# Key sums of an attention softmax added one head at a time, in place of two heads at once

**Profile.** One profiled execution on the slowest core, in us unless ns is written; L12 is line 12 of the kernel. 1 busy time (PEld: TensorE's weight loads), 2 busy tenths in 40 slices (PEclk: granted clock), 3 DMA queues, 4 the chain that ended last, 5 costly groups with the idle time before them and its releaser, 6 DMA issues.

```text
span 2191.0 us, 45802 instructions
## 1 busy us (share of the span) xinstructions
PE 2096.0 (96%) x15502; PEld 1386.2 (63%) x15502; DVE 1687.5 (77%) x5875; ACT 1238.2 (57%) x2562; POOL 752.2 (34%) x1068
## 2 busy tenths in 40 slices
PE   6999999999999999999999999999999999999988
PEld 4676665757566676666757566676665757566554
DVE  7597786868778697786978878697786978878554
ACT  2546466574646646466574656646466574656634
POOL 4624243351424424243351424424243351424300
PEclk9999999999999999999999999999999999999988
DMA  5221212102121121222202121121212102121000
GB/s 161 64 57 27 70 45 62 41 19 71 39 65 42 27 71 27 64 51 52 50 20 71 38 65 41 29 71 27 68 46 56 47 20 71 38 60 46 7 11 7
DMA packets 86025, 106.52 MB, mean 49 GB/s; under 512 B 13728, under 2 KB 44192, under 8 KB 85664
## 3 DMA queue, kind: packets, MB, share of 16 engines
q1 hardware_dynamic: 84176, 101.31, 18.9%
q10 hardware_dynamic: 1616, 2.28, 0.3%
HBM read 13.36 MB, written 4.19 MB: 8 GB/s over the span
## 4 chain that ended last, share of the span: by engine, by line
PE 74%; DVE 13%; issue 5%; ACT 4%; SPq 2%; DMA 2%; DVEq 0%; POOL 0%; ACTq 0%; PEldq 0%; POOLq 0%
PE bank L1077 12%; PE bank L1026 7%; PE bank L991 7%; PE bank L1179 6%; PE bank L1027 6%; PE bank L1129 5%; PE bank L1004 4%; PE bank L1041 3%; DVE bank L785 3%; PE bank L910 3%; PE bank L912 2%; PE bank L911 2%; PE bank L1062 2%; DVE xn L727 2%; PE bank L1091 2%
## 5 line engine op out<-in xcount | busy, mean ns | idle before, releaser
L785 DVE CUSTOM_DVE_ANT_0 bank<-bank,res,s_null 128x384 f32<-128x384 f32 (+3 forms) x1024 | 519.2, 552 | 48.1 <-PE bank L991 42.6
L785 DVE CUSTOM_DVE_ANT_0 bank<-bank,res 128x512 f32<-128x512 f32 (+3 forms) x1024 | 469.2, 526 | 64.3 <-PE bank L1004 62.7
L555 ACT ACTIVATE probs<-bank 128x384 f32<-128x384 f32 (+1 forms) x768 | 366.0, 532 | 193.1 <-PE bank L1027 190.6
L567 ACT ACTIVATE probs<-bank 128x384 f32<-128x384 f32 (+1 forms) x768 | 340.2, 536 | 93.2 <-PE bank L1041 91.3
L446 POOL TENSOR_SCALAR_AFFINE_SELECT probs<-probs 128x256 f32<-128x256 f32 x512 | 196.0, 411 | 550.0 <-ACT probs L555 550.0
L1026 PE MATMUL bank<-q_two,k_lead 128*128 128x256 f32 (+2 forms) x1024 | 331.3, 339 | 3.1 <-DMA q_max<-max_t 1.3
L1077 PE MATMUL bank<-probs,v 128*64 128x512 f32 (+3 forms) x2048 | 328.4, 444 | 1.9 <-POOL probs L446 1.7
L991 PE MATMUL bank<-k_lead,q_two 128*128 128x256 f32 (+2 forms) x1024 | 293.8, 355 | 22.1 <-DMA q_max<-q_max 5.3
L1027 PE MATMUL bank<-q_max,k_rest 128*128 128x256 f32 (+2 forms) x1024 | 312.1, 323 | 0.0
L785 DVE DVE_READ_ACCUMULATOR2_ANT rowmax<- 128x1 f32 x2048 | 289.0, 141 | 0.3
L459 POOL TENSOR_TENSOR key_sum<-key_sum,probs 128x512 f32<-128x512 f32 (+1 forms) x256 | 257.6, 1006 | 20.1
(11 more groups left out here) (152 smaller groups left out, 3208.9 us busy)
## 6 DMA issues: line engine op xcount, KB each, us to landing
q_two<-q_max SPq DMA_DIRECT2D x256, 128.0 KB, 2.3
q_two<-q_rest SPq DMA_DIRECT2D x256, 128.0 KB, 2.3
q_max<-q_max SPq DMA_DIRECT2D x128, 128.0 KB, 2.3
x_t<-x_dram SPq DMA_DIRECT2D x32, 256.0 KB, 3.1
q_max<-max_t SPq DMA_DIRECT2D x256, 4.0 KB
out<-x_t SPq DMA_DIRECT2D x16, 256.0 KB, 2.5
q_st<-max_t SPq DMA_DIRECT2D x128, 8.0 KB
probs<-stg_dram SPq DMA_DIRECT2D x1, 1536.0 KB, 12.3
```

What stands on the lines that cost most here:

```text
L555: nc.scalar.activation(probs[0][:, h % GH, a:b], ps[:, 0:b - a], ACT.Exp, scale=float(D0) ** -0.5).then_inc(drained(stp), 1)
L567: nc.scalar.activation(probs[1][:, j, a:b], ps[:, 0:b - a], ACT.Exp, scale=float(D1) ** -0.5).then_inc(drained(name), 1)
L785: last = v.tensor_tensor_reduce(ps[:, at:at + w], ps[:, at:at + w], R("maskq")[:, T - w:T], 1.0, s_null[:, h, qb:qb + 1] if layer == 0 els ...
```

**Old kernel.**

- median of 3 executions: 2194.01 us (2192.8 to 2201.23)
- the profiled execution: 2192.73 us, of which the span is 2191.0 us
- mean granted TensorE clock: 0.992 of full speed
- busy: TensorE matmul, VectorE, ScalarE, GpSimd: 2096.0, 1687.5, 1238.2, 752.2 us
- chain that ended last, by engine: TensorE 74%, VectorE 13%, issue 5%, ScalarE 4%, GpSimd 0%
- L459, all adds: 384 instructions, 493.3 us (235.7 + 257.6)
- L446, triangles: 512 instructions, 196.0 us

**Reference program.**

```python
xn = _layernorm(x, axis=-1)
q = (xn @ Wq).reshape(b, n, 16, 64).transpose(0, 2, 1, 3) * 64 ** -0.5
kv = concatenate([broadcast(null_kv), xn @ Wkv], axis=1)
sim = einsum('bhid,bjd->bhij', q, kv)            # causal mask on sim
attn = softmax(sim, axis=-1)
out = einsum('bhij,bjd->bhid', attn, kv) ; s = out @ Wout
x = x + s * silu(ffn(xn))                        # then layer 1, of the same build
```

**Modification.**

`add_keys` loops over the two heads and issues the three adds for each head by itself; each add covers half as many elements, and there are six for three. The semaphore counts are adapted.

```diff
-        keys_added = counting("keys_added", 3 * H // 2)
+        keys_added = counting("keys_added", 3 * H)
...
             def add_keys(i, h):
 
-                pr, total = probs[0][:, (h - 1) % GH:h % GH + 1, :], key_sum[:, (h - 1) % (2 * GH):h % (2 * GH) + 1, :]
                 if h % GH == 1 and (i >= 1 or h >= 2 * GH):
                     pool.wait_ge(probs_used, count(i, probs_used, h // GH - 1))
                 pool.wait_ge(selected, count(i, selected, h + 1))
-                for n, (kb, wide) in enumerate(((1, 384), (2, 256), (3, 128))):
-                    at = KOFF[kb]
-                    if n >= 1:
-                        pool.wait_ge(keys_added, count(i, keys_added, 3 * (h // 2) + n))
-                    nc.gpsimd.tensor_tensor(total[:, :, 384 - wide:384], (pr[:, :, P:T] if n == 0 else total[:, :, 384 - wide:384]),
-                                            pr[:, :, at:at + wide], ALU.add).then_inc(keys_added, 1)
+                for head in (h - 1, h):
+                    pr, total = probs[0][:, head % GH, :], key_sum[:, head % (2 * GH), :]
+                    for n, (kb, wide) in enumerate(((1, 384), (2, 256), (3, 128))):
+                        at = KOFF[kb]
+                        if n >= 1:
+                            pool.wait_ge(keys_added, count(i, keys_added, 3 * head + n))
+                        nc.gpsimd.tensor_tensor(total[:, 384 - wide:384], (pr[:, P:T] if n == 0 else total[:, 384 - wide:384]),
+                                                pr[:, at:at + wide], ALU.add).then_inc(keys_added, 1)
...
-                    pe.wait_ge(keys_added, count(i, keys_added, 3 * GH // 2 * (g + 1)))
+                    pe.wait_ge(keys_added, count(i, keys_added, 3 * GH * (g + 1)))
```

**Outcome.** About level: a run takes 0.47% less time than it did.

With the key sums added one head at a time the kernel takes 2186.45 us (median of 10 executions, 2185.02 to 2190.64), beside 2195.72 us of the kernel before (10 executions, 2192.75 to 2203.66). The ratio is 0.9953 with a 95% interval of 0.9939 to 0.9967: a gain of 0.3 to 0.6%. The profiled execution took 2185.66 us, with a span of 2183.9 us for 2191.0. The lines of the program from the adds on have moved down by one, so L727 is now L728, and L1091 is L1092.

The account below looks back on a forecast made before the run. The prediction took TensorE, its matmuls busy 96% of the span, to bound the kernel. It summed -12 us at xn, +7 at the first denominators and about 1 in the first image to about -5: 2189 us, range 2179 to 2202.

Parts of the forecast that it names:

- TensorE bounds the kernel: Whole kernel: TensorE's matmuls are busy 96% of the span, GpSimd 34%, so the split counts only where TensorE waits.
- 100 us more busy: GpSimd: adds one head at a time make it 100 us busier in all, most of it falling into 1,439 us idle.
- 0.8 us a pair: GpSimd's adds for two heads: 4.4 us for 3.85, with gaps between dependent adds about 0.8 us more.
- The durations of the halved adds: GpSimd's adds for one head: 1010, 730 and 460 ns, from about 2.15 ns an element and 185 ns fixed.
- xn would end about 0.8 us sooner: Second layer's xn on VectorE: with an add of 1.01 us in front, TensorE gets most of it, 15 times, -12 us.
- the first denominators would come 0.45 us later: First group's denominator: of 0.8 us longer adds some 0.45 us reach TensorE, about 15 times, +7 us.
- About 1 us more in the first image: First image: a loss of about 1 us, added to the sum with no source given.
- The sum: Whole kernel: -12 + 7 and about 1 us more in the first image, given as about -5 us.
- about -5 us: Whole kernel: the net change forecast, a small gain inside half a per cent, with 2189 us as the time.
- The side: Whole kernel: a small net gain, faster rather than slower; slower by over 0.5% was given 0.1.
- The bound of half a per cent: Whole kernel: the time stays within 0.5%, chance 0.7; faster by over 0.5% was given 0.2.
- The way to the other side: Second layer's xn: it ends no sooner and the denominators' delay stays, 2202 us; slower by over 0.5% given 0.1.

**Why the prediction was right, and where its terms were off.**

The main cause of the outcome: in each of 15 images VectorE's normalisation of the second layer (xn, four instructions of 128x128) runs beside GpSimd's adds for the first pair of heads of the next image, its last instruction is held until the running add ends, and TensorE stands for it. The add that it meets was 1.85 us long and is 1.05 us now, so TensorE starts 0.8 us sooner in each image, 12.8 us in all. Against that stand 5.8 us which the longer adds of the second pair of heads cost at the first group's denominators (matmuls that sum the adds' result and wait for all the adds of four heads). With the first pair split alone the kernel took 2180.4 us, with only the other seven pairs split 2200.97 us, beside 2195.47 us for the kernel before: the gain sits in one pair, the loss in the others.

- That TensorE bounds the kernel, and that the longer adds on GpSimd would mostly vanish in its idle time: right. The span fell while GpSimd's busy time rose from 752.2 to 815.3 us. The "100 us more busy" was too much, since the 0.8 us a pair counted gaps between dependent adds, in which the engine is not busy; the instructions alone are 0.55 us a pair longer (4408 for 3853 ns), and with the gaps a pair is 0.65 us longer.
- The durations of the halved adds, from a line through three sizes (185 ns and about 2.15 ns an element): 1010, 730 and 460 ns forecast, 1011, 735 and 458 measured, and a piece of 192 elements took 600 ns for an estimate of 598.
- That xn would end about 0.8 us sooner and TensorE get nearly all of it, 12 us: right in cause and size (0.80 us in the image that was read, 12.8 us over 15). Cutting the add in four, to 0.60 us each, gave 19.0 us there and 2175.78 us in all, and letting it run only after xn gave 23.5 us there and 2170.61 us in all: the shorter the instruction that VectorE meets, the larger the gain. The last xn instruction took 1.83 us beside an add of 1.85 us, and 1.03 us after the split, beside an add of 1.05 us. The Trainium skill, "SBUF — State Buffer", section "Who interferes with whom", says that VectorE in its two-port mode and GpSimd share a pair of ports and that whoever issues first holds it for its whole instruction, while the other waits. The traces agree in who waits and for how long; in which mode xn runs they do not show.
- That the first denominators would come 0.45 us later, 7 us in all: right in cause, a little too large. It was 0.38 us an image, 5.8 us. The term that was mis-sized is the longer adds: from its first add to its last the second pair took 4.01 us before (1074.60 to 1078.61, in the lines below) and 4.66 us after (1069.64 to 1074.30), 0.65 us more and not 0.8. The slack was not the whole 0.41 us between the last add and the matmul either, since 0.14 us of it is still there when TensorE waits: 0.65 less 0.27 is the 0.38 measured.

```profile
1074.60 1.84 POOL L459 TENSOR_TENSOR key_sum<-probs 128x768 f32<-128x768 f32 x1
1076.52 2.09 POOL L459 TENSOR_TENSOR key_sum<-key_sum,probs 128x512 f32<-128x512 f32 x2
```

- "About 1 us more in the first image": this step failed. The term stood in the sum without a source. TensorE did wait longer for a zeroing there (2.29 us for 1.69), but in the first image VectorE also has one-time conversions to do, which meet the same adds, and the prediction had no term for them. They gained: one of them took 1.87 us beside an add of 1.82 us and 0.32 us after the split, the next 1.38 and then 0.38 us, and the row maxima that TensorE needs next were ready at 52.30 us in place of 55.13. Against it TensorE waited for the key sums of the first three groups (0.65, 0.83 and 1.06 us), and when the second image's steady part began the two had cancelled (0.04 us).
- The sum: -12 + 7 + 1 is -4 us, which from 2194.01 us gives 2190; the "about -5 us" and 2189 us match the sum without its last term. In the traces it is -7.1 us, from 1.2 us less loss at the denominators, 0.8 more at xn, 1.0 less in the first image, and -0.1 from places outside the sum. The medians differ by 9.3 us, and the ratio's interval holds 7 to 13 us, so the gain forecast is about half of the measured one. The side held. The bound of half a per cent held for the median ratio alone (0.47%), and its interval reaches to 0.61%. Of the 9.3 us some 2 are not in the comparison of traces: the execution of the kernel before that was traced lies 3 us under its median, and that of the kernel after 0.8 us under its own.
- The way to the other side, that xn would not end sooner because twice as many instructions take VectorE's place as often: it did not happen where TensorE waits, since there only the last xn instruction meets an add (in one image the last two). With four pieces for one, all back to back, xn ended 0.08 us after the first piece. It does happen in part at the first layer's xn, where each of the four instructions now meets an add: they take 2.87 us together for 3.09. TensorE does not wait for them, and the prediction did not consider them.

The share of the chain misleads here. GpSimd went from 0% to 5% of the chain that ended last while the kernel got faster. As soon as TensorE waits 0.3 us for the last add, the chain runs back through all the adds of the pair, nearly 5 us of them; its cost is the 0.38 us that TensorE was late.

**What to carry to other kernels.**

An engine that is idle two thirds of the time can still set the pace: look at which instruction of another engine takes its normal length in one place and several times that elsewhere (332 ns at best and 1832 ns at worst here), and at what ran beside it. The remedy is to shorten or move the one long instruction that a critical one meets, not all of its kind: splitting one pair of eight was worth 14.4 us of span (12.7 of them at xn), splitting the other seven cost 6.4, and moving the adds behind xn with no split at all was worth 21.9. Before splitting anything, look for the consumer with the least slack (0.27 us here, at the first denominators), because three extra instructions made the adds ahead of it 0.65 us longer.

**What the runs showed of the hardware that was not expected.**

The holding goes both ways. Timeline of the first image of the kernel before and, in the second fence, of the kernel after:

```profile
48.59 2.39 POOL L446 TENSOR_SCALAR_AFFINE_SELECT probs<-probs 128x256 f32<-128x256 f32 x4
51.06 1.82 POOL L459 TENSOR_TENSOR key_sum<-probs 128x768 f32<-128x768 f32 x1
...
50.74 0.33 DVE L684 CAST ones_two<-o 128x128 fp32r<-128x128 f32 x1
51.09 1.87 DVE L685 CAST bp_two<-o 128x128 fp32r<-128x128 f32 x1
53.00 1.38 DVE L686 TENSOR_TENSOR bp_two<-o,bp_two 32x128 fp32r<-32x128 f32 x1
...
54.85 0.28 DVE L792 TENSOR_TENSOR max_t<-bank,max_t 16x128 fp32r<-16x128 f32 x1
```

```profile
45.13 0.69 DVE L644 CAST qk_lead<-probs 128x1024 fp32r<-128x1024 f32 x1
...
45.13 1.55 POOL L460 TENSOR_TENSOR key_sum<-probs 128x384 f32<-128x384 f32 x1
46.75 2.46 POOL L460 TENSOR_TENSOR key_sum<-key_sum,probs 128x256 f32<-128x256 f32 x2
...
45.85 1.91 DVE L645 TENSOR_TENSOR qk_rest<-probs,qk_lead 128x1024 fp32r<-128x1024 f32 x1
47.79 1.11 DVE L680 CAST sel<-probs 128x1024 fp32r<-128x1024 f32 x1
...
50.81 0.32 DVE L686 CAST bp_two<-o 128x128 fp32r<-128x128 f32 x1
51.17 0.38 DVE L687 TENSOR_TENSOR bp_two<-o,bp_two 32x128 fp32r<-32x128 f32 x1
...
51.49 1.00 POOL L460 TENSOR_TENSOR key_sum<-probs 128x384 f32<-128x384 f32 x1
...
52.02 0.28 DVE L793 TENSOR_TENSOR max_t<-bank,max_t 16x128 fp32r<-16x128 f32 x1
```

In the kernel before, VectorE's conversion of 128x128 elements took 0.33 us, and the next one, of the same size, 1.87 us beside the add that it met. In the other direction, in the kernel after, a GpSimd add of 384 that started together with VectorE's conversion of 1024 elements a partition (0.69 us) took 1.55 us for its usual 1.01. The next two, which met the rest of VectorE's subtraction (1.91 us, to 47.76) and a further conversion (1.11 us), took 2.46 for 1.26. In this stretch the two engines take turns, one instruction each. VectorE's instructions that read a matmul bank show nothing of the kind: the maxima (`max_t`) took their 0.28 us, 52.02 to 52.30, inside an add that ran from 51.49 to 52.49, the mean of the row maxima's largest group went from 552 to 551 ns with the split, and that of the query remainders (L756) from 688 to 687.
